# Ranking the edges of a graph network: one-hots kept on chip, equal keys counted on TensorE, both keys in one instruction

## The diff under test

All one-hots of the low bits (`lo`) and of the high parts (`hi`) are built in the counting block, eight chunks to an instruction, in bf16, and stay in SBUF. The ranking loop takes them from there: `lo` is turned by a product with the identity, ScalarE keeps the result, TensorE multiplies it with itself (with a mask added) to mark earlier edges with the same low bits, and a product of that mask with `hi` is added to the looked-up table row in PSUM. VectorE then picks three values instead of four, and no longer makes one-hots or counts within the chunk; GpSimd makes no one-hots and only scatters. The running sum handles both keys in one instruction; the loops are written out with no branches. In the diff, lines taken out of functions shown above are mostly left out. The fields are loaded to whole records before the fills are issued, and each record is completed in place. In `sort_tables` the comparison by `src` is gone, and what needs the `src` keys comes after the comparison by `dst`. A key's lock travels as a quarter added to its rank.

```diff
+        PAD = P
+        code, high = m.sb("code", [P, 2, NK], BF16), m.sb("high", [P, 2 * NC])
+        iota_b, ident_b, not_before = m.sb("iota_b", [P, NT], BF16), m.sb("ident_b", [P, P], BF16), m.sb("not_before", [P, 2, P], BF16)
+        lo, hi = m.sb("lo_hot", [P, NK, P], BF16), m.sb("hi_hot", [P, NK, NT], BF16)
+        count = m.sb("count", [P, 3, NT])
+        scan = [m.sb(f"scan{j}", [P, 2, PAD + NT]) for j in range(2)]
+        found, slot = m.sb("found", [P, NT]), m.sb("slot", [P, NT])
+        tab = m.sb("tab", [P, 2, 3, NT])
...
+        recs = m.sb("recs", [P, NC, REC], I32)
+        rank = m.sb("rank", [P, NC, 2], U32)
+        rld, numbered = m.sem("fields_loaded"), m.sem("edges_numbered")
+        batches = [(c, min(BATCH, NK - c)) for c in range(0, NK, BATCH)]
...
+                sp.dma_start(recs[:, :, :], cols_in["fields"]).then_inc(rld, 16)
...
+            @block.gpsimd
+            def _(pool):
+                pool.wait_ge(rld, 16)
+                nc.gpsimd.iota(recs[:, :, R_EID], pattern=[[P, NC]], base=0, channel_multiplier=1).then_inc(numbered, 1)
...
+                nc.vector.tensor_copy(iota_b[:, :], C.iota[:, :]).then_inc(split, 1)
+                nc.vector.tensor_copy(ident_b[:, :], C.ident[:, :]).then_inc(split, 1)
+                for k in range(2):
+                    nc.vector.tensor_scalar(not_before[:, k, :], C.upper[:, :], -1.0, None, ALU.add).then_inc(split, 1)
+                for buf in scan:
+                    nc.vector.memset(buf[:, :, :], 0.0).then_inc(split, 1)
...
+                dve.wait_ge(split, 8)
+                nc.vector.tensor_copy(code[:, :, :], parts_i[:, :, :]).then_inc(split, 1)
+                nc.vector.tensor_copy(high[:, :], parts_i[:, 1, 0:2 * NC]).then_inc(split, 1)
+                dve.wait_ge(split, 10)
+                for c, w in batches:
+                    for part, hot, width in ((0, lo, P), (1, hi, NT)):
+                        nc.vector.tensor_tensor(hot[:, c:c + w, :],
+                                                iota_b[:, 0:width].rearrange("p (o e) -> p o e", o=1).broadcast_to([P, w, width]),
+                                                code[:, part, c:c + w].rearrange("p (c o) -> p c o", o=1).broadcast_to([P, w, width]),
+                                                ALU.is_equal).then_inc(coded, 1)
+                dve.wait_ge(counted, 1)
                 for k in range(3):
-                    nc.vector.tensor_copy(count[k][:, :], Hp[k][:, 0:NT]).then_inc(small, 1)
+                    nc.vector.tensor_copy(count[:, k, :], Hp[k][:, 0:NT]).then_inc(small, 1)
...
+                for i, (c0, w) in enumerate(batches):
+                    pe.wait_ge(coded, 2 * i + 2)
+                    for c in range(c0, c0 + w):
+                        t = c // NC
+                        ins = nc.tensor.matmul(Hp[t][:, 0:NT], lo[:, c, :], hi[:, c, :], start=c % NC == 0, stop=c % NC == NC - 1 or c == NK - 1)
+                ins.then_inc(counted, 1)
...
+                both = count[:, 0:2, :].rearrange("p k t -> p (k t)")
+                nc.tensor.matmul(Sp[1][:, 0:2 * NT], C.ones[:, :], both, start=True, stop=True).then_inc(summed, 1)
+                nc.tensor.matmul(Sp[0][:, 0:2 * NT], C.upper[:, :], both, start=True, stop=True).then_inc(summed, 1)
...
+                inside, whole = (bank[:, 0:2 * NT].rearrange("p (k t) -> p k t", k=2) for bank in Sp)
+                a, b = scan
+                dve.wait_ge(summed, 1)
+                link(nc.vector.tensor_copy(a[:, :, PAD + 1:PAD + NT], whole[:, :, 0:NT - 1]))
+                sh = 1
+                while sh < NT:
+                    link(nc.vector.tensor_tensor(b[:, :, PAD:PAD + NT], a[:, :, PAD:PAD + NT], a[:, :, PAD - sh:PAD + NT - sh], ALU.add))
+                    a, b = b, a
+                    sh *= 2
+                dve.wait_ge(summed, 2)
+                link(nc.vector.tensor_tensor(tab[:, 0, 0:2, :], a[:, :, PAD:PAD + NT], inside, ALU.add))
+                link(nc.vector.tensor_scalar(found[:, :], count[:, 0, :], 0.0, None, ALU.is_gt))
+                link(nc.vector.tensor_tensor(found[:, NT - 1:NT], found[:, NT - 1:NT], C.node_ok[:, :], ALU.mult))
+                link(nc.vector.tensor_tensor(slot[:, :], tab[:, 0, 0, :], count[:, 0, :], ALU.add))
+                link(nc.vector.scalar_tensor_tensor(out=slot[:, :], in0=slot[:, :], scalar=-1.0 - ZROW, in1=found[:, :], op0=ALU.add, op1=ALU.mult))
+                    link(nc.vector.tensor_scalar(tab[:, par, 2, :], slot[:, :], float(ZROW), None, ALU.add))
+                link(nc.vector.tensor_copy(C.slot_of[0][:, :], tab[:, 0, 2, :]))
+                link(nc.vector.tensor_scalar(found[:, :], count[:, 2, :], 0.0, LOCKED, ALU.is_gt, ALU.mult))
+                link(nc.vector.tensor_tensor(tab[:, 0, 0, :], tab[:, 0, 0, :], found[:, :], ALU.add))
...
+        hot = m.sb("hot", [P, 4, 2, P])
+        earlier = m.sb("earlier", [P, 2, 2, P], BF16)
+        junk = m.sb("junk_table", [P, 3, NT])
+        value = m.sb("value", [P, 2, 3])
...
+            @block.tensor
+            def _(pe):
+                def turn(s, r):
+                    if s >= 2:
+                        pe.wait_ge(hotted, s - 1)
+                    for k in range(2):
+                        ins = nc.tensor.matmul(C.bank[r][:, k * P:(k + 1) * P], lo[:, k * NC + s, :], ident_b[:, :], start=True, stop=True)
+                    ins.then_inc(turned, 1)
+                def match(s, r):
+                    pe.wait_ge(hotted, s + 1)
+                    if s >= 2:
+                        pe.wait_ge(masked, s - 1)
+                    nc.tensor.matmul(C.bank[2 + r][:, 0:2 * P], ident_b[:, :], not_before[:, :, :].rearrange("p k e -> p (k e)"), start=True, stop=False)
+                    for k in range(2):
+                        ins = nc.tensor.matmul(C.bank[2 + r][:, k * P:(k + 1) * P], hot[:, s % 4, k, :], hot[:, s % 4, k, :], start=False, stop=k == 1)
+                    ins.then_inc(matched, 1)
+                def update(s, r):
+                    if s >= 2:
+                        pe.wait_ge(added, s - 1)
+                    for k in range(2):
+                        ins = nc.tensor.matmul(C.bank[4 + r][:, k * NT:(k + 1) * NT], lo[:, k * NC + s, :], hi[:, k * NC + s, :], start=True, stop=True)
+                    ins.then_inc(upd, 1)
+                def look(s, r):
+                    pe.wait_ge(masked, s + 1)
+                    if s:
+                        pe.wait_ge(added, s)
+                    if s >= 2:
+                        pe.wait_ge(found_at, 3 * (s - 1))
+                    out = C.bank[6 + r]
+                    nc.tensor.matmul(out[:, 0:NT], hot[:, s % 4, 0, :], tab[:, r, 0, :], start=True, stop=False)
+                    nc.tensor.matmul(out[:, 0:NT], earlier[:, r, 0, :], hi[:, s, :], start=False, stop=True)
+                    nc.tensor.matmul(out[:, NT:3 * NT], hot[:, s % 4, 1, :], tab[:, r, 1:3, :].rearrange("p f t -> p (f t)"), start=True, stop=False)
+                    nc.tensor.matmul(out[:, NT:2 * NT], earlier[:, r, 1, :], hi[:, NC + s, :], start=False, stop=True).then_inc(looked, 1)
+                walk(NC, [(4, look), (2, match), (2, update), (0, turn)])
+            @block.scalar
+            def _(act):
+                def keep_hot(s, r):
+                    act.wait_ge(turned, s + 1)
+                    if s >= 4:
+                        act.wait_ge(looked, s - 3)
+                    nc.scalar.activation(hot[:, s % 4, :, :], pairs(C.bank[r]), ACT.Copy).then_inc(hotted, 1)
+                def mask(s, r):
+                    act.wait_ge(matched, s + 1)
+                    if s >= 2:
+                        act.wait_ge(looked, s - 1)
+                    nc.scalar.activation(earlier[:, r, :, :], pairs(C.bank[2 + r]), ACT.Relu).then_inc(masked, 1)
+                def pack(s, r):
+                    act.wait_ge(found_at, 3 * s + 3)
+                    nc.scalar.activation(rank[:, s, :], value[:, r, 0:2], ACT.Copy)
+                    nc.scalar.activation(recs[:, s, R_RANKS:R_MAPS + 1], value[:, r, 1:3], ACT.Copy)
+                    nc.scalar.activation(recs[:, s, R_LOCK:R_LOCK + 1].bitcast(F32), value[:, r, 0:1], ACT.Copy).then_inc(packed, 1)
+                act.wait_ge(rld, 16)
+                act.wait_ge(numbered, 1)
+                walk(NC, [(1, keep_hot), (3, mask), (6, pack)])
...
+                def table(s, r):
-                    if not first(s, 1):
-                        dve.wait_ge(tabbed, s)
+                    if s:
+                        dve.wait_ge(added, s)
                         dve.wait_ge(looked, s)
-                    nc.vector.tensor_tensor(tab[:, 1 - par, :, 0, :], tab[:, par, :, 0, :], run[par], ALU.add).then_inc(tabbed, 1)
-                def find(s, par):
+                    nc.vector.tensor_tensor(tab[:, 1 - r, 0:2, :], tab[:, r, 0:2, :],
```

(170 more changed lines are left out.)

118 lines of the change are left out of this document (8 added, 110 removed).

## What the kernel has to compute

```python
edge_index = jnp.stack([src, dst])                       # E = 9435 edges, N = 18870 nodes
# layer 0, four times:
h = xn @ conv_w[i]
agg = jax.ops.segment_sum(h[src] * edge_weight[:, None], dst, num_segments=N)
# layer 1:
locked = jnp.zeros((n,), dtype=bool).at[node_lock].set(True)
lock = locked[dst] | (src == dst)
# layer 3:
node_new = jax.ops.segment_sum(node2edge, src, num_segments=N) + jax.ops.segment_sum(node2edge, dst, num_segments=N)
```

## The kernel as it stood

| what | value |
|---|---|
| median of 3 runs | 4846.68 us (4844.78 to 4849.33) |
| the profiled execution's own time | 4844.58 us, span 4843.1 us |
| start of the product that opens the running sum (L260) | 130.02 us |
| first instruction of the ranking loop (L342) | 150.22 us |
| last scatter issued (L443); reading back issued (L549) | 441.14 us; 446.86 us |
| first cast (L568), first copy of the compare loop (L622), last accumulator read (L627) | 465.40 us; 476.49 us; 570.4 us |
| busy in 240 to 300 us (ranking) | PE 36.10, DVE 54.96, ACT 15.72, POOL 50.88 us; granted clock 0.89 |
| busy in 480 to 540 us (comparing) | PE 35.97, DVE 36.50, ACT and POOL 0 us; granted clock 0.50 |

### Its profile

How to read it: one execution, slowest core, us unless ns; L and a number is a source line. 1 busy time by engine, 2 the same in 40 slices (tenths; PEclk the granted TensorE clock), 3 DMA queues, 4 the chain that set the end, 5 groups by cost and what they waited for, 6 DMA issues and landing times. The chain is left out here.

```text
span 4843.1 us, 68519 instructions
## 1 busy us (share of the span) xinstructions
PE 3662.8 (76%) x17046; PEld 2838.1 (59%) x17046; DVE 3004.1 (62%) x9010; ACT 1679.2 (35%) x4054; POOL 2105.5 (43%) x1984
## 2 busy tenths in 40 slices
PE   4563598887787849999699995999622536689985
PEld 1332466665676638888578884777411325568874
DVE  6796586665776647777566664788644435545553
ACT  0121073333776812221111110455444013345553
POOL 0685145554775435554233232777477544400000
PEclk5787599999887979999899998999855669899995
DMA  7101044444664332222211112766355656610019
GB/s 296 46 2 5 17 139 132 128 130 120 193 183 124 96 94 66 66 66 62 69 35 37 35 37 83 235 223 221 104 164 164 214 164 183 182 26 0 0 32 288
DMA packets 425740, 540.46 MB, mean 112 GB/s; under 512 B 72747, under 2 KB 367734, under 8 KB 425468
## 3 DMA queue, kind: packets, MB, share of 16 engines
q1 hardware_dynamic: 346077, 323.17, 20.7%
q0 software_dynamic: 79520, 215.56, 16.6%
HBM read 322.82 MB, written 215.73 MB: 111 GB/s over the span
## 5 line engine op out<-in xcount | busy, mean ns | idle before, releaser
L1722 DVE SCALAR_TENSOR_TENSOR l2e_M<-psum,coef,l2e_M 128x256 f32<-128x256 f32 x1332 | 582.4, 479 | 291.6 <-PE psum L1624 264.7
L1624 PE MATMUL psum<-l2e_Bhigh,l2e_gThigh 128*128 128x512 f32 x1480 | 581.8, 393 | 2.5 <-DVE l2e_M L1722 2.5
L1624 PE MATMUL psum<-l2e_Blow,l2e_gThigh 128*128 128x512 f32 x1480 | 578.5, 391 | 0.0
L1624 PE MATMUL psum<-l2e_Bhigh,l2e_gTlow 128*128 128x512 f32 x1480 | 577.8, 390 | 0.0
L1585 POOL TENSOR_TENSOR l2e_Mlow<-l2e_M,l2e_Mhigh 128x512 fp32r<-128x512 f32 x74 | 95.7, 1293 | 621.3 <-ACT l2e_Mhigh L1673 621.3
L1656 ACT ACTIVATE l2e_gThigh<-psum 128x512 fp32r<-128x512 f32 x74 | 44.3, 599 | 903.2 <-PE psum L1600 903.2
L1048 PE MATMUL psum<-l_W,l_aggT 128*128 128x256 f32 x1184 | 324.8, 397 | 0.0
L1624 PEld LDWEIGHTS psum<-l2e_Bhigh,l2e_gThigh 128*128 128x128 f32 x1480 | 279.4, 189 | 58.9 <-DVE l2e_M L1722 2.9
L1624 PEld LDWEIGHTS psum<-l2e_Bhigh,l2e_gTlow 128*128 128x128 f32 x1480 | 279.0, 189 | 58.7
L1624 PEld LDWEIGHTS psum<-l2e_Blow,l2e_gThigh 128*128 128x128 f32 x1480 | 279.4, 189 | 55.8
L915 POOL DMA_INDIRECT l_G<-sums,sorted_rec x222 | 240.0, 1081 | 142.9 <-PE psum L1035 95.1
(11 more groups left out here) (441 smaller groups left out, 9683.7 us busy)
## 6 DMA issues: line engine op xcount, KB each, us to landing
sums<-R SPq DMA_DIRECT2D x148, 256.0 KB
node_sums<-zero SPq DMA_DIRECT2D x1, 18944.0 KB
dense_sums<-zero SPq DMA_DIRECT2D x1, 18944.0 KB
na_X<-in_x SPq DMA_DIRECT2D x37, 512.0 KB, 5.0
x<-na_X SPq DMA_DIRECT2D x37, 512.0 KB, 3.7
node_sums<-l2e_res SPq DMA_DIRECT2D x74, 256.0 KB, 2.1
nd_X<-x SPq DMA_DIRECT2D x37, 512.0 KB, 3.5
x<-nd_X SPq DMA_DIRECT2D x37, 512.0 KB, 3.2
```

What stands on the lines that cost most here:

```text
L1624: ins = nc.tensor.matmul(C.bank[1 + (i + 2 * par) % 4][:, :], gT[x][:, par, 2 * j + h, :], B[y][:, h, 2 * p:2 * p + 2, :].rearrange("p b d ...
L1722: ins = nc.vector.scalar_tensor_tensor(out=out, in0=bank, scalar=c, in1=out, op0=ALU.mult, op1=ALU.add)
```

## Timing with the edit

Change in run time: -3.2%.

The changed kernel took 4689.84 us (median of 4 runs, 4686.07 to 4692.60) against 4845.73 us before (median of 4, 4841.04 to 4849.33). The ratio is 0.9678, 95% interval 0.9662 to 0.9695. The profiled execution's span is 4686.1 us (before 4843.1).

The account below looks back on a forecast made before the run. The prediction took GpSimd's two scatters, 2.5 us a chunk, as ranking's new bound, with stage gains coming off the end one for one. It summed 12 + 95 + 12 + 38 = 157 us to 4690 us, range 4655 to 4730 (8 in 10).

Parts of the forecast that it names:

- Counting gains nothing: Counting block: cheaper one-hots gain nothing, as the block ends when the DMA queue has issued the fills, at 129.5 us.
- Ranking begins earlier: Running sum before ranking: both keys in one instruction and the field load moved forward, start near 138 instead of 150.2 us.
- Ranking takes 2.5 us a chunk, set by GpSimd's scatters, 95 us less: Ranking loop: GpSimd's two scatters with issue are the new bound; about 200 us instead of 291, 91 to 95 less.
- Reading back: Before the comparison: the 27.20 us wait for the last source keys' load is no longer needed, 12 us less.
- The comparison, 38 us forecast: Comparison loop: half the transposes and compares go, and the copies; 1.27 to about 0.75 us a chunk, 38 us less.
- The layers are unchanged: After the first 571 us: nothing changes there, so what the earlier stages lose comes off the end one for one.
- feared half clock: Ranking loop, rival: TensorE at half clock and waiting on ScalarE's two evictions, 4.9 us a chunk, 4850 us or more.
- half clock alone: Ranking loop: TensorE at half clock without the wait on ScalarE's evictions, about 3.6 us a chunk, 4765 us.

## Review

### Why the prediction held, and which of its terms did not

The time was forecast at 4690 us and measured at 4689.84 us. That closeness is luck: three terms were off by 18, 28 and 9 us, and they cancel.

**The main cause.** Half of the gain is the ranking loop, 213.7 us instead of 290.9, and it comes from work taken off the two engines that had filled the loop. Before, GpSimd made two one-hots and issued two scatters for each chunk, one right behind the other. Its timeline before, 296 to 316 us:

```profile
302.10 0.63 POOL L322 TENSOR_SCALAR lo<-iota,key 128x128 bf16<-128x128 f32 x1
302.70 0.65 POOL L323 TENSOR_SCALAR hi<-iota,key 128x148 bf16<-128x148 f32 x1
303.53 1.05 POOL L443 DMA_INDIRECT rec_d<-rec,rank  x1 [0.18 <-issue]
304.89 0.96 POOL L443 DMA_INDIRECT rec_s<-rec,rank  x1 [0.30 <-issue]
305.89 0.62 POOL L322 TENSOR_SCALAR lo<-iota,key 128x128 bf16<-128x128 f32 x1
```

That is 3.79 us a chunk, and from 160 to 430 us GpSimd waited only 6.1 us for other engines; VectorE, with some 3.5 us of work a chunk (busy 54.96 of 60 us), waited 19.4 us. So by the trace GpSimd set the pace of 3.85 us, and VectorE was close behind. The change took the one-hots from GpSimd, which leaves 2.54 us a chunk, and 2.2 us from VectorE, which leaves 1.33 us of addition and picks. No run took the work from one of the two alone, so the share of each is not shown. An estimate from these rows: with VectorE alone relieved the loop would have stayed near 3.8 us, with GpSimd alone relieved near 3.5. The old loops written out with all work kept ran ranking in 286.9 us, only 4 us less and 3.79 us a chunk, again GpSimd's own time: the branches were not what held the old loop. In the new loop VectorE's work does count: with 1.1 us a chunk of it put back between the table addition and the picks, the kernel took 4782.31 us.

Most of the other half is the comparison loop: 93.5 us before, 54.0 with only its branches gone, 27.1 with the source half and the copies gone too and four banks in turn (these three were not separated). The changed sort_tables alone, in the kernel before, gave 78.7 us at the start of the layers.

**Counting gains nothing: right.** Its block ends when the DMA queue has issued the fills. TensorE waited 44.35 us for that instead of 26.04, and the running sum began at 130.76 instead of 130.02 us. The bf16 one-hots did get cheaper on VectorE (51.2 us in 40 instructions instead of 89.4 us in 312), to no effect on the time.

**Ranking begins earlier: 12 us forecast, 10.0 measured.** Right.

**Ranking takes 2.5 us a chunk, set by GpSimd's scatters, 95 us less: the step that failed.** The price of the scatters was right (0.97 us and 0.30 us of issue, 2.54 us a pair), but they did not set the pace. It was 2.78 us, and GpSimd stood idle for 0.54 us before the first scatter of each chunk instead of 0.30. The other two engines were forecast too dear: VectorE's addition and picks took 1.33 us and not 1.54, since the picks start 0.29 us apart though each lasts 0.36, and TensorE needed 1.78 us a chunk and not 2.0 to 2.6 once nothing held it up. The forecast added up each engine's work and did not follow the round through the engines: look-up 1.17 us, handover 0.13, table addition and three picks 1.33, handover 0.15. It closes because the picks of an old chunk stand behind an addition that needs the newest look-up, and the look-up after that needs the bank the picks read. With the picks first, ranking went to 2.59 us a chunk and the layers began 12.1 us earlier (4678.91 us); with ScalarE's two steps exchanged instead, nothing moved (2.78 us, 4694.62 us), although the profile names ScalarE as the releaser of TensorE. The 1.1 us of VectorE work that cost 95.6 us in the closed round cost 3.1 us with the picks first (4678.29 us). So ranking gave 77 us instead of 95, the upper end of the 91 to 95 us that had been worked out.

**Reading back, 12 us forecast: right,** 10.6 and 2.0 us before the first comparison.

**The comparison, 38 us forecast, 66.4 measured: mechanism right, size wrong.** The forecast took 0.75 us a chunk from TensorE's busy times one after the other. In the trace a chunk takes 0.37 us, since transpose and small products overlap. TensorE ran at half clock there before and after (granted clock 0.50). The forecast also did not see that 39.5 of the 93.5 us were the loop's own form: the kernel before with its loops written out shows it, and so did the last, written-out chunks of the trace before, 0.74 us apart.

**The layers are unchanged: forecast 0, measured -9.** The kernel after and the six experiments, the one with only its loops written out too, all take 1145.5 to 1146.8 us for the edges of the third graph layer (first to last gather), the profiled execution before 1139.9; and the stretch from the last correction of the first layer's edges to the first gather of the second layer varies between 366.3 and 371.0 us among kernels with the same code in it. From the first gather to the end of the span the kernel after and all six experiments take 4261.4 to 4264.4 us, only the profiled execution before 4254.6. So the 9 us do not grow with the change: the kernel before with nothing but its loops written out has them too (4263.4). One execution of the kernel before was profiled, and its times vary by 14 us from run to run (4839.07 to 4853.37), so whether the 9 us are a loss at all stays open.

The feared half clock did not come: between 180 and 300 us the granted clock was 1.00, against 0.83 in the same stretch before. The forecast had priced half clock alone at 3.6 us a chunk and 4765 us; its own terms add up to about 4771 us.

### What to carry to other kernels

Before putting an engine's summed work down as the bound of a pipelined loop, walk the round: follow each wait to the instruction that satisfies it and to what stands ahead of that one on its in-order engine, and add the handovers; the round may close through a buffer that is freed too late, and then idle engines are not free. Here the cure was the order of two independent steps, the one that frees a buffer ahead of the one that waits for new data. And when looking for the engine that is full, count the gaps put down to "issue" with its work: GpSimd was busy 50.88 of 60 us before, VectorE 54.96, and yet GpSimd was the one that hardly waited. Cheaper work in a block that ends on something else (here a fill being issued) buys nothing.

### What the runs showed of the hardware

- The releaser that the profile names need not be what the instruction waited for. For the look-up at 202.54 us it named ScalarE's mask that ended at 202.42 us, but that mask belongs to the next chunk; the look-up's own had ended at 199.64 us, and its picks ended at 202.39 us. With ScalarE's steps exchanged only the name changed. The Trainium skill, Perfetto Trace Analysis, Identifying Dependency Chains, says to look at the semaphores in the instruction's own text. In this case that would have settled it: the look-up waits for three semaphores, and when their counts are followed in order, only that of the picks is given just ahead of it.
- A loop with branches cost the comparison 0.53 us a chunk (93.5 - 54.0 = 39.5 us over 74 chunks), put down to "issue" on VectorE. The same rewriting gave ranking 4 us, where GpSimd had 3.78 us of work a chunk.
- The batched one-hots are bf16 in and out, and VectorE took 1224 ns for 1024 elements and 1390 ns for 1184, 1.04 ns for each further one; the fp32 selections of the kernel before took 343 ns for 128 and 361 for 148, 0.9 ns each. The Trainium skill, VectorE: DVE Perf Modes, Rules for kernel authors, gives twice the rate for `tensor_tensor` on dense, step-1 bf16. Here one operand is repeated along the innermost dimension, and the trace shows no doubling; that the repetition is the reason was not tried.
- GpSimd left at least 0.30 us before a scatter that followed another scatter, back to back or not, and 0.17 us before one that followed a one-hot (kernel before). Each ranking loop after the change has one pause of 3.0 to 3.6 us before a scatter, put down to "issue". What it is stayed open; in the kernel after, GpSimd was still about 1.8 us late when the loop ended.
